# Key heads spread by transfers, contiguous rows for the stacks of parts, and another order at the start, in a four-layer attention kernel

## What was changed

The steps `spread` are left on VectorE for the first two heads of batch 0 alone. KBD and KBC are filled with zeros by transfers at the start, and `scatter` copies the eight rows of each other head from KI or KC to its place. The columns of the weights of the float layers are put into another order on the host, so that a part in DRAM has the layout (part, dimension, head, column), and a block row of all heads is one contiguous run; the keys are packed to L.keys columns a head. High and middle parts go through DRAM as before; the low part goes from SBUF straight to its one block. The loads are ordered anew, in five groups; the steps that had the PSUM bank MB alone may take one of three; SCALED has two buffers; filling matmuls may begin at 4.2 us of the plan's time instead of 32; the bonuses differ.

```diff
-RUNS = ((5, 0, 2, 1), (3, 0, 1, 2), (0, 0, 0, 3))
+RUNS = {"q": ((5, 0, 1), (3, 0, 2), (0, 0, 2), (2, 0, 1)), "k": ((5, 2, 1), (3, 1, 2), (1, 1, 2), (0, 0, 1))}
-FILL_FROM, FILL_GAP, FILL_SHARE = 32.0, 0.7, 0.8
+FILL_FROM, FILL_GAP, FILL_SHARE = 4.2, 0.7, 0.8
-        self.step("PE", ("turn", name, b), b, 0.50, after, take="MB")
+        self.step("PE", ("turn", name, b), b, 0.50, after + [("load", 1)], take="bank")
...
-        SCALED = scratch(SEQ)
+        SCALED = [scratch(SEQ), EB0[:, 2 * NR * BANK:2 * NR * BANK + SEQ]]
-        parts_dram = {(w, L.name, b): nc.dram_tensor(f"{w}_parts_{L.name}_{b}", [L.H, 3, L.dh, SEQ], BF16).ap()
+        parts_dram = {(w, L.name, b): nc.dram_tensor(f"{w}_parts_{L.name}_{b}", [3, L.dh, L.H, SEQ if w == "q" else L.keys],
+                                                   BF16).ap()
...
                 if part == 0:
                     load(X[:, tiles_of(0), :], xv[:, tiles_of(0), :], loaded_x[0])
-                    load(W[:, 0:2, :], weights[:, 0:2, :], loaded_first)
+                elif part == 1:
+                    load(IDB[:, :], ident_b, loaded_masks)
+                    load(MASK[:, :, :], masks_c, loaded_masks)
+                    load(X[:, tiles_of(1), :], xv[:, tiles_of(1), :], loaded_x[1])
...
+                elif part == 2:
+                    load(KBD[:, 0, 2:H0, :].rearrange("p h c -> p (h c)"), zeros[:, 2 * SEQ:].partition_broadcast(P)
+                         .rearrange("p a n -> p (a n)"), zeroed[0])
...
+                elif part == 3:
+                    load(KBD[:, 1, :, :].rearrange("p h c -> p (h c)"), zeros.partition_broadcast(P)
+                         .rearrange("p a n -> p (a n)"), zeroed[1])
+                    load(KBC[:, :, :, :].rearrange("p b h c -> p (b h c)"), zeros[:, 0:B * H0 * CTX]
+                         .partition_broadcast(P).rearrange("p a n -> p (a n)"), zeroed[2])
...
+            def scatter(name, b, s):
+                sp = nc.sync
+                if name == "a1":
+                    sp.wait_ge(*zeroed[b].at("all"))
+                    sp.wait_ge(*quantised.at(("k", "a1", b)))
+                    for h in range(2 * s, 2 * s + 2):
+                        rows = slice(h * DH0, (h + 1) * DH0)
+                        sp.dma_start(KBD[rows, b, h, :], KI[rows, b, :]).then_inc(*scattered[b][s].tick("a1", 16))
...
-                sp.dma_start(dram[:, PARTS_ORDER[w].index(part), :, 0:n], PARTS[:, i, part, 0:n]).then_inc(
+                sp.dma_start(dram[PARTS_ORDER[w].index(part)].rearrange("d h c -> (d h) c"), PARTS[:, i, part, 0:n]).then_inc(
                     *parts_in_dram[w, b, part].tick(name, 16))
...
-                first_block, q_part, k_part, parts = RUNS[run]
-                sp.wait_ge(*parts_in_dram[w, b, parts - 1].at(name))
-                first = q_part if w == "q" else k_part
-                src = dram[:, first:first + parts, :, 0:n].rearrange("h t d c -> (t d) h c")
-                sp.dma_start(dst[first_block * L.dh:(first_block + parts) * L.dh, b, 0:L.H, 0:n], src).then_inc(
-                    *stacked[w, b].tick(name, 16))
+                first_block, first, parts = RUNS[w][run]
+                place = QS[:, b, 0:L.H, :] if w == "q" else keys_of(L, b)
+                rows = slice(first_block * L.dh, (first_block + parts) * L.dh)
+                if run < 3:
+                    for part in range(2 if run else 1):
+                        sp.wait_ge(*parts_in_dram[w, b, part].at(name))
+                    src = dram[first:first + parts].rearrange("t d h c -> (t d) (h c)")
+                    sp.dma_start(place[rows].rearrange("p h c -> p (h c)"), src).then_inc(*stacked[w, b].tick(name, 16))
+                else:
+                    sp.wait_ge(*parts_ready.at((w, name, b, 2)))
+                    n = SEQ if w == "q" else L.keys
+                    sp.dma_start(place[rows], PARTS[:, "qk".index(w), 2, 0:n]).then_inc(*stacked[w, b].tick(name, 16))
...
-                for h in range(per * s, per * (s + 1)):
-                    dst, src = (KBD[:, b, h, :], KI[:, b, :]) if L is A1 else (KBC[:, b, h, :], KC[:, b, :])
-                    dve.tensor_scalar(dst, src, HM[:, h:h + 1], None, ALU.mult).then_inc(
+                for h in range(2):
+                    dve.tensor_scalar(KBD[:, b, h, :], KI[:, b, :], HM[:, h:h + 1], None, ALU.mult).then_inc(
                         *keys_spread.tick((name, b, h)))
```

More of the change, by code:

```diff
@@ L141 @@
 BEFORE = {"sa": L1, "ca": SA, "l3": CA}
-FILL_FROM, FILL_GAP, FILL_SHARE = 32.0, 0.7, 0.8
+FILL_FROM, FILL_GAP, FILL_SHARE = 4.2, 0.7, 0.8
+PROJECTS = [(w, "a1", b) for b in range(B) for w in "kqv"] + [(w, "a2", b) for w in "kvq" for b in range(B)]
 UNIT_STEPS = ("scores", "max", "exp", "recip", "factor", "round", "rest", "ptrans", "pttake", "pv")
@@ L152 @@
 BONUS = {
-    ('', 'a1', 0): 15, ('', 'a1', 1): 12, ('', 'a1_o', 0): -72, ('', 'a1_o', 1): -23, ('', 'a2', 0): -161,
-    ('', 'a2', 1): -188, ('', 'a2_o', 0): 3, ('', 'a2_o', 1): 28, ('', 'ca', 0): -153, ('', 'ca', 1): -31,
-    ('', 'ca_o', 0): -13, ('', 'ca_o', 1): 302, ('', 'ca_x', 0): -11, ('', 'ff0', 0): 32, ('', 'ff2', 0): -33,
[4 rows of a table removed]
-    ('', 'sa', 0): -11, ('', 'sa', 1): -736, ('', 'sa_o', 0): 55, ('', 'sa_o', 1): -91, ('', 'sa_x', 0): 83,
[71 rows of a table removed]
-    ('take', 'a2_o', 1): -402, ('take', 'ca_o', 0): 19, ('take', 'ca_o', 1): 54, ('take', 'ca_x', 0): 1,
@@ L233 @@
-    ('take', 'ca_x', 1): 24, ('take', 'ff2_x', 0): -23, ('take', 'ff2_x', 1): -5, ('take', 'l1_o', 1): -19,
-    ('take', 'l1_x', 0): -36, ('take', 'l1_x', 1): 30, ('take', 'l3_x', 0): 7, ('take', 'l3_x', 1): 130,
-    ('take', 'ln1', 0): 35, ('take', 'ln1', 1): 52, ('take', 'ln2', 0): 113, ('take', 'ln2', 1): 36,
-    ('take', 'ln3', 0): -10, ('take', 'ln3', 1): 1, ('take', 'sa_o', 0): -8, ('take', 'sa_o', 1): -25,
[4 rows of a table removed]
-    ('turn', 'a2_o', 0): -28, ('turn', 'a2_o', 1): -55, ('turn', 'ca_o', 1): 123, ('turn', 'ca_x', 1): 1,
[3 rows of a table removed]
@@ L245 @@
-    ('turn', 'sa_o', 0): 97, ('turn', 'sa_o', 1): -148, ('turn', 'sa_x', 0): -2, ('turn', 'sa_x', 1): -22,
-    ('values', 'ca', 0): -14, ('values', 'ca', 1): 460, ('values', 'l1', 0): 62, ('values', 'l1', 1): 32,
-    ('values', 'l3', 0): 237, ('values', 'l3', 1): -135, ('values', 'sa', 0): 122, ('values', 'sa', 1): 1,
[7 rows of a table added]
+    ('', 'sa_o', 0): 110, ('', 'sa_o', 1): 150, ('', 'sa_x', 0): -9, ('', 'sa_x', 1): 24, (0, 'ca', 0): -184,
[72 rows of a table added]
+    ('take', 'a2_o', 1): 34, ('take', 'ca_o', 0): -14, ('take', 'ca_o', 1): -58, ('take', 'ca_x', 1): 102,
@@ new lines @@
+    ('take', 'ff2_x', 0): 11, ('take', 'l1_o', 1): 3, ('take', 'l1_x', 1): 78, ('take', 'l3_x', 0): -98,
+    ('take', 'l3_x', 1): 8, ('take', 'ln1', 0): 2, ('take', 'ln3', 0): 8, ('take', 'ln3', 1): -58,
+    ('take', 'sa_o', 0): -138, ('take', 'sa_o', 1): 5, ('take', 'sa_x', 0): -16, ('take', 'sa_x', 1): 86,
[4 rows of a table added]
+    ('turn', 'a1_o', 0): 116, ('turn', 'a1_o', 1): -71, ('turn', 'a2_o', 0): -25, ('turn', 'ca_o', 0): 153,
+    ('turn', 'ca_o', 1): -5, ('turn', 'ca_x', 0): -87, ('turn', 'ca_x', 1): 86, ('turn', 'ff2_x', 0): -102,
[3 rows of a table added]
@@ L248 @@
+    ('turn', 'sa_o', 0): 62, ('turn', 'sa_o', 1): 281, ('turn', 'sa_x', 0): -102, ('turn', 'sa_x', 1): 446,
+    ('values', 'ca', 0): 8, ('values', 'ca', 1): 36, ('values', 'l1', 0): -7, ('values', 'l1', 1): 8,
+    ('values', 'l3', 1): -49, ('values', 'sa', 0): 9, ('values', 'sa', 1): -14,
 }
@@ L293, in output @@
         self.take_rows(L.name + "_o", b, after)
-        self.step("PE", ("out", L.name, b), b, 0.90, [("take", L.name + "_o", b)], take="MB")
+        self.step("PE", ("out", L.name, b), b, 0.90, [("take", L.name + "_o", b)], take="bank")
         self.step("DVE", ("add", L.name, b), b, 0.72, [("out", L.name, b), bias and ("bias", bias, b)],
@@ L299, in quantised @@
     def quantised(self):
-        for part, landing in enumerate((3.5, 11.0, 27.0)):
-            self.step("SP", ("load", part), 0, 0.50, [], landing=landing)
-        self.rounded_last = None
+        for part, (cost, landing) in enumerate(((0.94, 2.5), (4.6, 2.3), (1.4, 6.5), (1.4, 17.0), (6.0, 24.0))):
+            self.step("SP", ("load", part), 0, cost, [("load", part - 1)] if part else [], landing=landing)
         for b in range(B):
-            self.pre_norm("ln1", b, ("load", 0))
+            self.pre_norm("ln1", b, ("load", b))
             for w in "kqv":
@@ L323, in project @@
         key = (w, L.name, b)
-        rows = ("take", "ln1" if L is A1 else "ln2", b) if L is A1 or w == "q" else ("load", 1)
-        self.step("PE", ("project",) + key, b, 0.12 + 0.8 * n / SEQ, [rows, self.rounded_last], take="MB")
+        rows = ("take", "ln1" if L is A1 else "ln2", b) if L is A1 or w == "q" else ("load", 2)
+        j = PROJECTS.index(key)
+        self.step("PE", ("project",) + key, b, 0.12 + 0.8 * n / SEQ, [rows, ("load", 1)], take="bank")
```

(148 more changed lines are left out.)

29 lines of the change are left out of this document (13 added, 16 removed), and 168 rows, old and new, of the table BONUS.

## The computation

```python
def _fq(x, delta, zp, n_bits):
    xi = _round_ste(x / delta) + zp
    return (jnp.clip(xi, 0.0, 2.0 ** n_bits - 1.0) - zp) * delta
def _attn(x, ctx, wq, wk, wv, wo, bo, dq, dk, dv, dw):     # layer 0: a1 with ctx = x, a2 with the context
    ...
    sim = jnp.einsum('bhid,bhjd->bhij', _fq(q, dq, 128.0, 8), _fq(k, dk, 128.0, 8)) * SCALE
    attn = jax.nn.softmax(sim, axis=-1)
    out = jnp.einsum('bhij,bhjd->bhid', _fq(attn, dw, 0.0, 8), _fq(v, dv, 128.0, 8))
    return out.transpose(0, 2, 1, 3).reshape(b, n, D) @ wo + bo
x = _attn(h1, h1, ...) + x; x = _attn(h2, context, ...) + x; x = a * gelu(g) @ ff_w2 + ff_b2 + x    # layer 0
scores = jnp.einsum('bhqd,bhkd->bhqk', Q, K) / jnp.sqrt(jnp.float32(hd))                          # layers 1 to 3
```

## Baseline

| | before |
|---|---|
| median of 3 runs | 532.12 us (531.84 to 533.66) |
| the profiled execution's own time | 529.95 us |
| its span in the profile | 527.7 us |
| PE, PEld busy | 425.7 us (81%), 275.1 us (52%) |
| DVE busy | 379.1 us (72%) |
| ACT, POOL busy | 301.1 us (57%), 174.4 us (33%) |
| granted TensorE clock, mean | 0.972 |
| DMA | 24980 packets, 23.10 MB; HBM read 17.33 MB |

### Its profile

One profiled execution on the slowest core, in us unless ns is written; L12 is line 12 of the kernel. 1 busy time (PEld: TensorE's weight loads), 2 busy tenths in 40 slices (PEclk: granted clock), 3 DMA queues, 4 the chain that ended last, 5 costly groups with the idle time before them and its releaser, 6 DMA issues.

```text
span 527.7 us, 11567 instructions
## 1 busy us (share of the span) xinstructions
PE 425.7 (81%) x4101; PEld 275.1 (52%) x4101; DVE 379.1 (72%) x930; ACT 301.1 (57%) x810; POOL 174.4 (33%) x335
## 2 busy tenths in 40 slices
PE   1678777788887778889989679899999569999893
PEld 0336444465555556576554445556666426477561
DVE  4499999999999878644567469667645426586564
ACT  1397887778879989612748104546672145810342
POOL 3067777688787788701000000000000000120000
PEclk9998999999999999999999979999999798999997
DMA  7930000000000000003211804500005340003311
GB/s 260 291 113 4 1 2 2 1 1 2 15 2 16 2 2 1 2 11 81 61 34 39 128 17 72 111 4 2 15 2 84 31 83 6 12 15 80 76 30 40
DMA packets 24980, 23.10 MB, mean 44 GB/s; under 512 B 9418, under 2 KB 23850, under 8 KB 24490
## 3 DMA queue, kind: packets, MB, share of 16 engines
q1 hardware_dynamic: 24924, 22.37, 18.8%
HBM read 17.33 MB, written 4.81 MB: 42 GB/s over the span
## 4 chain that ended last, share of the span: by engine, by line
PE 31%; DVE 25%; issue 13%; DMA 12%; ACT 9%; POOL 6%; SPq 2%; POOLq 0%; DVEq 0%; ACTq 0%
DVE MX L1287 6%; POOL SCRATCH L1679 5%; PE PVb L1139 5%; PE PAIR L1120 4%; ACT EB L1533 4%; DMA BIG<-MT 4%; DVE SCRATCH L1322 3%; PE PAIR L1089 3%; PE MBb L944 3%; PE MBb L1049 2%; PE MBb L927 2%; DVE NM L1422 2%; DVE NM L1425 2%; DMA q_parts_l<-PARTS 2%; DMA k_parts_sa<-PARTS 2%
## 5 line engine op out<-in xcount | busy, mean ns | idle before, releaser
L1679 POOL TENSOR_SCALAR SCRATCH<-EB,RW 128x512 f16<-128x512 f32 (+1 forms) x224 | 124.8, 557 | 18.0
L1533 ACT ACTIVATE EB<-PAIR,NM 128x512 f32<-128x512 f32 (+1 forms) x256 | 126.4, 509 | 4.6 <-issue 1.0
L1638 POOL TENSOR_TENSOR RS<-VE,HALF 128x4 f32<-128x4 f32 x16 | 16.5, 1033 | 285.1 <-DVE VE L1204 173.4
L1287 DVE TENSOR_REDUCE MX<-PAIR 128x2 f32<-128x1024 f32 x64 | 77.4, 1213 | 2.4 <-PE PAIR L968 2.2
L989 PE MATMUL PAIR<-IDH,SCRATCH 128*128 128x128 f16 (+1 forms) x640 | 49.5, 222 | 14.8 <-POOL SCRATCH L1679 14.1
L911 PE MATMUL PAIR<-MASK,IDB 128*128 128x256 bf16 x450 | 58.6, 274 | 0.0
L1120 PE MATMUL PAIR<-BIG,KS 98*77 98x512 bf16 (+4 forms) x190 | 49.7, 348 | 8.6 <-DMA BIG<-MT 6.9
L1089 PE MATMUL PAIR<-KS,BIG 96*128 96x77 bf16 (+4 forms) x424 | 43.8, 237 | 15.7 <-DMA KS<-k_parts_sa 6.7
L1322 DVE TENSOR_SCALAR SCRATCH<-PAIR 128x1024 bf16<-128x1024 f16 (+1 forms) x80 | 53.7, 675 | 3.1 <-PE PAIR L989 2.9
L968 PE MATMUL PAIR<-BIG,SCRATCH 128*128 128x512 bf16 x128 | 45.8, 395 | 9.1 <-ACT EB L1533 5.8
L1533 ACT ACTIVATION_READ_ACCUMULATOR EB<-PAIR,NM 128x1 f32 x256 | 52.6, 206 | 0.0
(11 more groups left out here) (131 smaller groups left out, 761.6 us busy)
## 6 DMA issues: line engine op xcount, KB each, us to landing
V<-in_v_c SPq DMA_DIRECT2D x1, 2048.0 KB
KS<-in_zeros_c SPq DMA_DIRECT2D x1, 1536.0 KB
q_parts_l<-PARTS SPq DMA_DIRECT2D x12, 128.0 KB
BIG<-q_parts_l SPq DMA_DIRECT2D x4, 384.0 KB
W<-in_weights SPq DMA_DIRECT2D x1, 1216.0 KB, 7.9
Rrows<-in_rows SPq DMA_DIRECT2D x1, 1024.0 KB, 5.4
BIG<-q_parts_l SPq DMA_DIRECT2D x4, 256.0 KB
q_parts_sa<-PARTS SPq DMA_DIRECT2D x6, 128.0 KB
```

The costliest lines, as they stand in the source:

```text
L1287: ins = dve.tensor_reduce(MX[:, g % NR, 0:2], banks[:, :, :], AX_X, ALU.max)
L1533: ins = act.activation(E[:, r, bank, at:at + L.keys], banks[:, bank, at:at + L.keys], ACT.Exp, bias=NM0[:, r, i:i + 1], scale=Scalar.scale ...
L1679: ins = pool.tensor_scalar(PQ[:, r, bank, at:at + L.keys], E[:, r, bank, at:at + L.keys], RW[:, r, i:i + 1], ROUND_HALF, ALU.mult, ALU.add)
```

## On the chip

Run time went up by 2.2%.

| | before | after |
|---|---|---|
| median of the runs | 531.98 us | 543.75 us (541.88 to 545.19) |
| ratio, 95% interval | | 1.0218 (1.0172 to 1.0263) |
| the profiled execution's own time, its span | 529.95, 527.7 us | 544.63, 542.8 us |
| DVE busy | 379.1 us | 365.4 us |
| granted TensorE clock, mean | 0.972 | 0.919 |

The kernel became slower by 2.2%. The profiles are of one execution each, so their times differ a little from the medians. These rows of the changed kernel answer to the earlier trace rows: busy time by stretch, with the columns named there.

A forecast was written before the change was run, and what follows sets the result against it. The prediction took VectorE to bound a1's stretches and a chain of waits for parts to bound the float layers; 15 us from spreads, 10 and 5 from stacks and 2 at the start sum to 32, so 532.1 becomes 500 us, range 484 to 517.

The forecast's parts named there:

- VectorE bounds a1 and a2: From 35 to 178 us, mostly units of a1: VectorE is the limit, busy 76.47 of 77 and 65.00 of 66 us.
- leaving out 62 spreads: On VectorE, 62 of 64 spreads go, 18.0 us by medians; counted as a gain of 15 us.
- renewing the start: At the start, a second buffer and more banks may bring 2 us.
- the limit that had been named: ScalarE in a1's stretches, next after VectorE at 62.10 and 55.79 us; without the spreads VectorE is still about as long.
- contiguous rows make the reads shorter: Stacks of the float layers: contiguous rows, if they help, shorten reads of the queries, by up to half of 7.79 us.
- up to half off a read: Queries of sa: contiguous rows, if they help, save up to half of the 7.79 us read.
- saves the second trip of 6.42 us: Keys of sa: the low part, computed last, makes one trip, worth 6.42 us if the first trip stays as long.
- The way named for a slower end: Heads' transfers queue behind loads, with 4.5 MB zeros added: about 550 us, or 535 keeping VectorE's 15; chance of slower 0.07.
- a gain of 15 us: Stacks of the float layers: 10 us for both batches of sa, 5 us for l1, ca and l3 together.

## Review

### Why the prediction was wrong

The main cause of the slowing is the low part's copy straight from SBUF, which goes out together with the reads of the stacks. With the low part sent through DRAM again, and no other part of the change undone, the changed kernel took 531.2 us instead of 543.8, as long as the kernel before. Added to the kernel before with contiguous rows, the straight copy took it from 525.4 to 541.7 us. What TensorE waits for are the stacks: it stands idle 47.2 us in front of the first matmuls that need one, where it was 15.7 us before.

The books by parts: with the reads of the stacks cut to two heads (an eighth of the bytes, in l3 a quarter; the other heads' rows keep what lay there) the changed kernel took 486.8 us and the kernel before with contiguous rows 507.1 us. So 20.3 us are gained outside the reads, and the reads cost 57.0 us in the changed kernel and 18.3 in the other, 38.7 us more. Contiguous rows, alone in the kernel before, gain 6.6 us. These parts make up the 11.8 us by the way they are formed; they divide the loss and don't test it.

Point by point:

- That VectorE bounds a1 and a2, and that leaving out 62 spreads and renewing the start would bring 15 and 2 us: right in sum. The last output of a2 was taken from PSUM at 209.4 instead of 228.6 us, 19.2 us earlier, and from 112 to 178 us ScalarE was busy 60.78 of 66 us beside VectorE's 59.22, the limit that had been named. The two shares, and the new bonuses beside them, were not measured apart.
- That contiguous rows make the reads shorter: right in sign. Alone in the kernel before they brought 6.6 us (525.4 us). That they take up to half off a read is not shown: a read of the keys of sa took 6.14 us there instead of 6.42.
- That the low part, with one trip instead of two, saves the second trip of 6.42 us for the keys of sa, if the first stays as long: **this step failed.** The second trip stayed and the first grew. The middle part of the keys still goes to DRAM and back, and that now ends last: its write, behind the copy and the reads of the queries, landed after 12.25 us instead of 7.92, and the read behind it took 6.01 us, so 18.3 us stand where 14.3 stood. With the low part through DRAM again, and one read of 24 rows in place of a read of 16 rows and a copy, they were 14.7 us. The whole exchange costs 12.5 us in one order and 16.3 in the other; no run shows a saving.
- The way named for a slower end, transfers of heads queued behind the loads, didn't happen: TensorE stood idle 4.0 us in front of the scores of a1, less than the 9.1 us of before. The kernel became slower by the stacks, which had been put down as a gain of 15 us.
- The range left this out because each part had been summed with its own sign, and no price stood for a transfer that has to share a queue with others at the moment when all of them are awaited.

For the queries of l1 the trace shows the same as for the keys of sa. Before, the first two reads moved beside the write of the low part, and one read of 4.27 us was left: in the DMA view from 237 to 250 us (share of 16 engines, 40 slices of 0.325 us) a gap from 242.5 to 243.5 us stands between them.

```profile
DMA  4039243598999853100065678852000000010000
```

After, SyncE issued the copy and all three reads between 223.4 and 225.5 us. The copy had moved by 226.1 us, the reads behind it went on, and the first matmul began at 235.4 us, 12.0 us after the low part was ready, where it had been 8.8.

What stays open: 26.2 of the 38.7 us (38.7 less 12.5). They hang on the reads as well, but neither reads in pieces of 1 KB (545.9 us) nor rows 18 KB apart in DRAM instead of 16 (543.0 us) nor a plan told of landings of 9 and 6 us (547.0 us) gave any of them back. That last kernel had its clock back, 0.963 beside 0.919, so a higher clock alone doesn't bring them back either. That the changed order hides less of the reads is argued from the 18.3 and 57.0 us, not shown by an order that hides more.

Why the reads land later with the straight copy than with a write in its place was not found. The copy brings 128 partitions into 8. The Trainium skill, page "SBUF — State Buffer", section "Door 1: The DMA port swizzle", says that DMA bandwidth depends on how many of 16 SBUF ports the partitions reach, and by its rule 8 neighbouring partitions reach two. The trace doesn't bear this out as the reason by itself: the queries' copy of l1 goes into the same 8 partitions in two kernels, and its 128 KB moved within 1.5 us where it went out in front of the reads (the changed kernel), and in some 3.2 us at no more than 109 GB/s where it went out behind them (the kernel before with the copy added). No run here moved the same bytes to other partitions.

### What to carry to other kernels

A transfer that is taken out of a chain is worth its length only if nothing else still makes the same trip and what remains doesn't move together: before removing a stage, write down which transfers will end last without it and when all of them must have landed. Cutting the bytes of a suspected transfer to an eighth, in both the old and the new kernel, tells within two runs how much time hangs on it in each order. Less idle time in front of a group is a gain only if it isn't filling work that took its place: count the filling matmuls too. Where an order is planned from assumed landings, compare them with the trace first: here 3.0 us stood in the plan, and 9.9 us passed from the last issue of a stack's reads (225.5 us) to the first matmul that used it (235.4 us).

### What the runs showed of the hardware that was not expected

- Whether a block row was read in one piece of 16 KB or in sixteen of 1 KB made no gain in the changed kernel (543.8 and 545.9 us), while fewer and longer pieces brought 6.6 us in the kernel before.
- From 225 to 232 us, reads of the queries of l1 with the end of a straight copy in front moved at 109 GB/s; with the end of a write to DRAM in front, reads into the same rows, 768 instead of 640 KB, moved at 131 GB/s.
- The same copy of 128 KB into the same 8 partitions moved within 1.5 us in front of three reads and in some 3.2 us behind them.
